# Spectral slots: two sets of result banks, and four banks instead of six for the filtered inputs

## The chip, the cores and the metric

The kernel runs on 1 core of one Trainium2 chip. Its time is device microseconds of one execution; the kernel before took 3167.96 us in the median of three runs (3166.44, 3167.96 and 3173.08). Beside them one execution was taken with the hardware profiler; that one took 3164.15 us.

## The reference, cut to what matters

The program is a four-layer network on an image of 2 x 128 channels x 64 x 64: neighbourhood attention, a convolutional attention, then linear attention with a spectral filter bank, then causal attention with a mixture of experts. The change lies in the spectral filter bank alone, which the reference computes with Fourier transforms:

```python
def _stu_conv(phi, u, n):
    Vf = jnp.fft.rfft(phi, n=n, axis=0)
    Uf_p = jnp.fft.rfft(u, n=n, axis=1)
    Uf_m = jnp.fft.rfft(u * sgn3, n=n, axis=1)
    U_plus = jnp.fft.irfft(Vf[None, :, :, None] * Uf_p[:, :, None, :], n=n, axis=1)[:, :sl]
    ...
    return (U_plus, U_minus)

def _compute_spectral(u, sigma, phi, Mpp, Mpm):
    U_plus, U_minus = _stu_conv(phi, u, PADDED_SL)
    s = sigma ** SIGMA_POW
    out = jnp.einsum('btkd,k,kde->bte', U_plus, s, Mpp)
    out = out + jnp.einsum('btkd,k,kde->bte', U_minus, s, Mpm)
    return out
```

So each of 16 filters (k) is applied along the 4096 positions of each of 128 channels and 2 batches, and the filtered inputs are then mixed over channels with a 128 x 128 matrix for each filter, once for the plain and once for the sign-alternating input, and summed over the filters.

## The kernel before, in words

The filter bank runs as three stages, one after the other, with a barrier of all engines between them (`spectral_bank`). `spectral_inputs` transforms blocks of 64 positions into 64 frequency slots; `spectral_slots` filters and mixes every slot; `spectral_outputs` transforms back. Only `spectral_slots` is changed.

In `spectral_slots` the work goes by *chunks*: one slot with four of its sixteen filters, so 4 chunks for a slot and 256 in all. Two slots form a *pair* (32 pairs, 8 chunks each); the two chunks of a pair with the same four filters form a *group* (128 groups).

- **Filtering** (`convolve(n)`, matmuls on line 1691): for each batch b, two halves of the array work on the two parities side by side. Each batch fills two PSUM banks of 512 columns, so a chunk fills four. Every product is made of three matmuls of split operands (high x low, low x high, high x high), which gives 12 matmuls or 6 side-by-side pairs for a chunk. The banks are the tiles `psV`, taken in a ring of `NPV`, six of them.
- **Splitting**: ScalarE copies each of the four banks into a rounded "high" part (line 1736, tile `sl_vh`), VectorE writes bank minus high as the "low" part (line 1754, `sl_vl`). VectorE's increment of `v_split` is what frees a bank: `convolve` waits for it before the first matmul of each batch, with a lead set by `NPV`.
- **Mixing** (`mix(g, part)`, line 1709): half a group, 24 matmuls or 12 side-by-side pairs. The contraction over 128 channels is cut in two halves of 64, each into its own bank, `psY[0]` and `psY[1]`. The four groups of a pair add into these two banks, so they hold a result only after eight mixing parts.
- **Results** (`outputs(p)`): ScalarE copies `psY[0]` to SBUF in two instructions (line 1729), VectorE adds `psY[1]` in two (line 1748, increments `y_out`), and SyncE stores the sum with four DMAs (line 1619).

TensorE's order is written out: chunks 0, 1 and 2 are filtered first, and then one mixing part and one chunk alternate; the chunk is three ahead. So between the last mixing part of pair p-1 and the first of pair p stands exactly one chunk, number 8p+2. The first mixing part of pair p waits for `y_out` of pair p-1, since it writes into the same two banks. ScalarE and VectorE take chunks in order, and do the results of pair p-1 after chunk 8p+1 (`at == 1`), that is ahead of chunk 8p+2. GpSimd splits filters and inputs (lines 1655 to 1667), two chunks of filters ahead; SyncE loads filters four chunks ahead and issues the store of pair p-1 at chunk 8p+4 of its own loop.

Of the kernel before, what the change touches and what calls it, by code (L numbers as in the profile page):

```python
# [15 lines left out]
ALU = mybir.AluOpType  # L16
# [1540 lines left out]
def spectral_slots(nc, T, G):  # L1557
# [4 lines left out]
    NPV, NFI, NFR, EARLY = 6, 2, 4, 8  # L1562
# [3 lines left out]
    with ExitStack() as ctx:  # L1566
# [9 lines left out]
        psY = [pb(f"sl_psY{i}", [128, CH]) for i in range(2)]  # L1576
# [9 lines left out]
        y_bank = lambda half, q: psY[half][:, q * 256:(q + 1) * 256].rearrange("p (m r) -> p m r", r=HALF)  # L1586
# [3 lines left out]
        with S.block() as block:  # L1590
# [87 lines left out]
            def _(e):  # L1678
# [17 lines left out]
                def mix(g, part):  # L1696
                    p, kc = divmod(g, KC)
                    if part == 0:
                        e.wait_ge(S["v_split"], 8 * (g + 1))
                        if kc == 0 and p >= 1:  # L1700
                            e.wait_ge(S["y_out"], 2 * p)
                    for k in range(part * KM, (part + 1) * KM):
                        for x in range(2):
                            right = [t[:, :, k, :].rearrange("p i (q x c) -> p q i x c", q=2, x=2)[:, :, :, x, :] for t in v[g % 2]]
                            left = [G[m][x][:, kc * KN + k, :] for m in ("Mh", "Ml")]
                            for z, (pl, pr) in enumerate(((0, 1), (1, 0), (0, 0))):
                                for half in range(2):
                                    rows = slice(half * R, (half + 1) * R)
                                    mm = e.matmul(psY[half][:, :], left[pl][rows, :], right[pr][rows],  # L1709
                                                  start=kc == 0 and k == 0 and x == 0 and z == 0,  # L1710
                                                  stop=kc == KC - 1 and k == KN - 1 and x == 1 and z == 2)
                    mm.then_inc(S["mixed_s"], 1)
# [10 lines left out]
            def _(e):  # L1723
                def outputs(p):
# [3 lines left out]
                    for q in range(2):  # L1728
                        e.activation(y_part(p, q), y_bank(0, q), ACT.Copy).then_inc(S["y_half"], 1)

                for n in range(CHUNKS):
# [6 lines left out]
                    if at == 1 and p >= 1:  # L1738
                        outputs(p - 1)
# [3 lines left out]
            def _(e):  # L1743
                def outputs(p):
                    for q in range(2):
                        e.wait_ge(S["y_half"], 2 * p + q + 1)
                        y = y_part(p, q)
                        e.tensor_tensor(y, y_bank(1, q), y, ALU.add).then_inc(S["y_out"], 1)

                for n in range(CHUNKS):  # L1750
# [5 lines left out]
                    if at == 1 and p >= 1:  # L1756
                        outputs(p - 1)
# [813 lines left out]
```

## Time and profile before

| | us |
|---|---|
| median of three runs | 3167.96 |
| the profiled execution | 3164.15 |
| its span, first to last instruction | 3162.4 |
| the stage of the spectral slots, first to last matmul | 1155.16 to about 2213.5 |
| TensorE busy over the span | 2886.2 |
| VectorE, ScalarE, GpSimd busy over the span | 1931.8, 1436.7, 1081.1 |

The stage is a third of the program. A timeline row gives the start in us from the beginning of the span, how long the merged instructions took together, the engine (PE is TensorE's matmuls, PEld its weight loads), the line of the kernel, the operation, out<-in by the program's names, the shape, the number of instructions merged, and in brackets the idle time of the engine before them with what ended it. Matmuls overlap in the array, so a matmul's own duration says little; the distance from one start to the next tells what TensorE needs for one.

### The profile page before, as it was taken

To read this page: it belongs to the slowest core of one execution; us is meant where nothing else is said; L and a number is where in the kernel's file an instruction comes from. 1 tells how busy PE (TensorE), PEld (TensorE's weight loads), DVE (VectorE), ACT (ScalarE), POOL (GpSimd) and SP (SyncE) were. 2 spreads that over 40 slices of the span, in tenths; PEclk is the share of its full clock that TensorE was granted. 3 is DMA by queue.
4 is the path that set the end of the run, shared out by engine and by line. 5 is a ranking of instruction groups with operands and counts; after the bars stand their busy time and mean duration, and the time that the engine had idled before them with its cause. 6 is when DMAs were issued, how large, how long until landed. Compare 5 with 4: busy or idle time off the path is not lost. (4 is left out here: it accounts for less than half of the span.)

```text
span 3162.4 us, 61588 instructions
## 1 busy us (share of the span) xinstructions
PE 2886.2 (91%) x23047; PEld 2268.1 (72%) x23047; DVE 1931.8 (61%) x3810; ACT 1436.7 (45%) x3075; POOL 1081.1 (34%) x1115
## 2 busy tenths in 40 slices
PE   5889999499976789999999999999779998999699
PEld 4667777234432559999999999899568887887455
DVE  5555567558844436666666666665457766775465
ACT  2545555221134225555555555554446675666200
POOL 3444444059914035555555555554100000000000
PEclk9999999699988799999999999999879999999699
DMA  7979784000003333444344443442200000000000
GB/s 165 176 171 181 159 182 113 6 9 1 1 3 117 127 75 80 87 84 88 80 86 88 83 89 79 87 88 54 64 7 1 1 1 1 1 1 1 8 24 30
DMA packets 419407, 213.43 MB, mean 67 GB/s; under 512 B 326260, under 2 KB 398604, under 8 KB 417324
## 3 DMA queue, kind: packets, MB, share of 16 engines
q1 hardware_dynamic: 401248, 199.32, 28.8%
q10 hardware_dynamic: 17868, 10.19, 1.7%
q8 instruction: 187, 3.06, 0.4%
q14 instruction: 104, 0.85, 0.1%
HBM read 177.82 MB, written 52.89 MB: 73 GB/s over the span
## 5 line engine op out<-in xcount | busy, mean ns | idle before, releaser
L1754 DVE TENSOR_TENSOR sl_vl_slot<-sl_psV_slot,sl_vh_slot 128x512 fp32r<-128x512 f32 x1024 | 635.7, 683 | 381.3 <-ACT sl_vh_slot L1736 379.4
L1736 ACT ACTIVATE sl_vh_slot<-sl_psV_slot 128x512 fp32r<-128x512 f32 x1024 | 529.6, 604 | 512.0 <-PE sl_psV_slot L1691 511.2
L1709 PE MATMUL sl_psY_slot<-sl_vl_slot,sp_Mh_sp 64*128 64x512 f32 x2048 | 430.8, 389 | 0.8 <-DVE sl_vl_slot L1754 0.3
L1709 PE MATMUL sl_psY_slot<-sl_vh_slot,sp_Mh_sp 64*128 64x512 f32 x2048 | 428.2, 386 | 0.0
L1709 PE MATMUL sl_psY_slot<-sl_vh_slot,sp_Ml_sp 64*128 64x512 f32 x2048 | 428.1, 386 | 0.0
L1667 POOL TENSOR_TENSOR sl_fl_slot<-sl_f_slot,sl_fh_slot 128x512 fp32r<-128x512 f32 x256 | 337.0, 1317 | 20.5
L1665 POOL CAST sl_fh_slot<-sl_f_slot 128x512 fp32r<-128x512 f32 x256 | 167.0, 652 | 450.9 <-PE sl_psV_slot L1691 449.5
L2150 DVE TENSOR_TENSOR ca_ptl_ca<-ca_psT_ca,ca_pth_ca 128x512 fp32r<-128x512 f32 (+1 forms) x272 | 183.8, 676 | 169.1 <-ACT ca_pth_ca L2087 169.1
L2087 ACT ACTIVATE ca_pth_ca<-ca_psT_ca 128x512 fp32r<-128x512 f32 (+1 forms) x272 | 159.0, 585 | 183.4 <-PE ca_psO_ca L87 180.1
L1709 PEld LDWEIGHTS sl_psY_slot<-sl_vl_slot,sp_Mh_sp 64*128 64x128 f32 x2048 | 221.0, 184 | 29.2 <-issue 12.8
L1709 PEld LDWEIGHTS sl_psY_slot<-sl_vh_slot,sp_Mh_sp 64*128 64x128 f32 x2048 | 220.9, 184 | 16.2
L1709 PEld LDWEIGHTS sl_psY_slot<-sl_vh_slot,sp_Ml_sp 64*128 64x128 f32 x2048 | 221.1, 184 | 15.5
L1691 PE MATMUL sl_psV_slot<-sl_fl_slot,sl_uh_slot 64*128 64x512 f32 x1024 | 215.1, 388 | 10.3 <-POOL sl_fl_slot L1667 10.2
L1691 PE MATMUL sl_psV_slot<-sl_fh_slot,sl_ul_slot 64*128 64x512 f32 x1024 | 214.8, 388 | 0.0
L1691 PE MATMUL sl_psV_slot<-sl_fh_slot,sl_uh_slot 64*128 64x512 f32 x1024 | 214.8, 388 | 0.0
L694 POOL TENSOR_TENSOR na_s_na<-na_s_na,na_nmax_na 128x400 f32<-128x400 f32 x128 | 109.4, 854 | 257.6 <-DVE na_nmax_na L574 239.9
L85 PE MATMUL ca_psO_ca<-ca_ptl_ca,ca_vh_ca 128*128 128x256 f32 (+1 forms) x546 | 176.9, 324 | 0.4 <-DVE ca_ptl_ca L2150 0.4
L2013 PE MATMUL ca_psT_ca<-ident,ca_s_ca 128*128 128x128 f32 x768 | 145.4, 276 | 29.8 <-DVE ca_ptl_ca L2150 14.9
L364 PE MATMUL na_psO_na<-na_v_na,na_pt_na 100*64 100x129 f32 x2048 | 141.9, 280 | 24.4 <-issue 24.4
L86 PE MATMUL ca_psO_ca<-ca_pth_ca,ca_vl_ca 128*128 128x256 f32 (+1 forms) x546 | 154.3, 283 | 0.0
L87 PE MATMUL ca_psO_ca<-ca_pth_ca,ca_vh_ca 128*128 128x256 f32 (+1 forms) x546 | 154.2, 282 | 0.0
L2078 ACT ACTIVATE ca_s_ca<-ca_s_ca,ca_nm_ca 128x512 f32<-128x512 f32 (+3 forms) x216 | 144.6, 670 | 20.3 <-DVE ca_nm_ca L2139 20.3
(396 smaller groups left out, 6142.6 us busy)
## 6 DMA issues: line engine op xcount, KB each, us to landing
sl_f_slot<-filt_hat SPq DMA_DIRECT2D x1024, 64.0 KB, 2.2
na_v_na<-na_windows SPq DMA_DIRECT2D x128, 390.0 KB
na_windows<-na_values SPq DMA_DIRECT2D x160, 113.8 KB, 7.3
na_values<-na_vo_na ACTq DMA_DIRECT2D x32, 260.0 KB, 9.0
u_hat<-fw_o_fwd SPq DMA_DIRECT2D x8, 1024.0 KB, 3.8
sl_u_slot<-u_hat SPq DMA_DIRECT2D x128, 64.0 KB, 2.2
y_hat<-sl_y_slot SPq DMA_DIRECT2D x128, 64.0 KB, 1.8
X<-in_x SPq DMA_DIRECT2D x8, 512.0 KB, 7.8
```

The source lines that it names most:

```text
L85: e.matmul(out, lh, rl, start=start, stop=False)
L86: e.matmul(out, ll, rh, start=False, stop=False)
L87: return e.matmul(out, lh, rh, start=False, stop=stop)
L1665: e.tensor_copy(high, raw).then_inc(S["f_high"], 1)
L1667: e.tensor_tensor(low, raw, high, ALU.subtract).then_inc(S["f_split"], 1)
L1691: mm = e.matmul(psV[(first + par) % NPV][:, :], u_in[u % 4][pu][rows, b, :], f_in[n % NFI][pf][rows, :], start=(x == 0), stop=(x == 2))
L1709: mm = e.matmul(psY[half][:, :], left[pl][rows, :], right[pr][rows], start=kc == 0 and k == 0 and x == 0 and z == 0, stop=kc == KC - 1 and ...
L1736: e.activation(v_out(0, n, q), bank(4 * n + q), ACT.Copy).then_inc(S["v_high"], 1)
L1754: e.tensor_tensor(v_out(1, n, q), bank(m), v_out(0, n, q), ALU.subtract).then_inc(S["v_split"], 1)
L2013: tr = e.transpose(psT[g % 2][:, at:at + 128], row(P, t, (2 * m + j) * 128, 128), T["ident"][:, :])
L2087: e.activation(pt[g % 2][0][:, 0:n], psT[g % 2][:, 0:n], ACT.Copy).then_inc(S["p_high"], 1)
L2150: e.tensor_tensor(pt[g % 2][1][:, 0:n], psT[g % 2][:, 0:n], pt[g % 2][0][:, 0:n], ALU.subtract).then_inc(S["p_low"], 1)
```

## The change

The results get two sets of two banks, `psY[p % 2][half]`, and the ring `psV` shrinks from six banks to four, so that all eight banks of PSUM remain in use. The first mixing part of pair p then waits for the results of pair p-2 in place of p-1 (and pair 1 no longer waits at all). ScalarE and VectorE do the results of pair p-1 after chunk 8p+2 in place of 8p+1. With `NPV` four, the first batch of chunk n waits until the first two banks of chunk n-1 are split, and the second batch until all four are; with six it was all of chunk n-2, and the first two banks of chunk n-1.

```diff
--- before.py
+++ after.py
@@ -1559,7 +1559,7 @@
 
     KC, KN = 4, NF // 4
     PAIRS, GROUPS, CHUNKS = SLOTS // 2, SLOTS // 2 * KC, SLOTS * KC
-    NPV, NFI, NFR, EARLY = 6, 2, 4, 8
+    NPV, NFI, NFR, EARLY = 4, 2, 4, 8
     HALF, KM = R // 2, KN // 2
     slot_of = lambda n: (n // (2 * KC) * 2 + n % 2, n // 2 % KC)
     last_chunk = lambda u: u // 2 * 2 * KC + 2 * (KC - 1) + u % 2
@@ -1573,7 +1573,7 @@
         v = [[sb(f"sl_v{p}{i}", [128, 2, KN, CH], F32R) for p in "hl"] for i in range(2)]
         y_sb = [sb(f"sl_y{i}", [128, 2 * B * 128]) for i in range(2)]
         psV = [pb(f"sl_psV{i}", [128, CH]) for i in range(NPV)]
-        psY = [pb(f"sl_psY{i}", [128, CH]) for i in range(2)]
+        psY = [[pb(f"sl_psY{i}{half}", [128, CH]) for half in range(2)] for i in range(2)]
         S = Stage(nc, ctx, [("u_loaded", 2), ("f_loaded", NFR), "u_high", "u_split", "f_high", "f_split", "v_in_psum_s",
                             "v_high", "v_split", "mixed_s", "y_half", "y_out", ("y_stored", 2), "y_early"])
 
@@ -1583,7 +1583,7 @@
             return bass.AP(v[n // 2 % 2][part], n % 2 * KN * CH + 128 * par + 64 * b,
                            [[2 * KN * CH, 128], [CH, KN], [384 - 256 * par, 2], [1, 64]])
 
-        y_bank = lambda half, q: psY[half][:, q * 256:(q + 1) * 256].rearrange("p (m r) -> p m r", r=HALF)
+        y_bank = lambda p, half, q: psY[p % 2][half][:, q * 256:(q + 1) * 256].rearrange("p (m r) -> p m r", r=HALF)
         y_part = lambda p, q: y_sb[p % 2][:, :].rearrange("p (m r q) -> p q m r", r=HALF, q=2)[:, q, :, :]
         bank = lambda m: psV[m % NPV][:, :].rearrange("p (k q c) -> p k q c", k=KN, q=2)
 
@@ -1697,8 +1697,8 @@
                     p, kc = divmod(g, KC)
                     if part == 0:
                         e.wait_ge(S["v_split"], 8 * (g + 1))
-                        if kc == 0 and p >= 1:
-                            e.wait_ge(S["y_out"], 2 * p)
+                        if kc == 0 and p >= 2:
+                            e.wait_ge(S["y_out"], 2 * (p - 1))
                     for k in range(part * KM, (part + 1) * KM):
                         for x in range(2):
                             right = [t[:, :, k, :].rearrange("p i (q x c) -> p q i x c", q=2, x=2)[:, :, :, x, :] for t in v[g % 2]]
@@ -1706,7 +1706,7 @@
                             for z, (pl, pr) in enumerate(((0, 1), (1, 0), (0, 0))):
                                 for half in range(2):
                                     rows = slice(half * R, (half + 1) * R)
-                                    mm = e.matmul(psY[half][:, :], left[pl][rows, :], right[pr][rows],
+                                    mm = e.matmul(psY[p % 2][half][:, :], left[pl][rows, :], right[pr][rows],
                                                   start=kc == 0 and k == 0 and x == 0 and z == 0,
                                                   stop=kc == KC - 1 and k == KN - 1 and x == 1 and z == 2)
                     mm.then_inc(S["mixed_s"], 1)
@@ -1726,7 +1726,7 @@
                     if p >= 2:
                         e.wait_ge(S["y_stored"][p % 2], 64 * (p // 2))
                     for q in range(2):
-                        e.activation(y_part(p, q), y_bank(0, q), ACT.Copy).then_inc(S["y_half"], 1)
+                        e.activation(y_part(p, q), y_bank(p, 0, q), ACT.Copy).then_inc(S["y_half"], 1)
 
                 for n in range(CHUNKS):
                     if n >= 4:
@@ -1735,7 +1735,7 @@
                         e.wait_ge(S["v_in_psum_s"], 4 * n + q + 1)
                         e.activation(v_out(0, n, q), bank(4 * n + q), ACT.Copy).then_inc(S["v_high"], 1)
                     p, at = divmod(n, 2 * KC)
-                    if at == 1 and p >= 1:
+                    if at == 2 and p >= 1:
                         outputs(p - 1)
                 outputs(PAIRS - 1)
 
@@ -1745,7 +1745,7 @@
                     for q in range(2):
                         e.wait_ge(S["y_half"], 2 * p + q + 1)
                         y = y_part(p, q)
-                        e.tensor_tensor(y, y_bank(1, q), y, ALU.add).then_inc(S["y_out"], 1)
+                        e.tensor_tensor(y, y_bank(p, 1, q), y, ALU.add).then_inc(S["y_out"], 1)
 
                 for n in range(CHUNKS):
                     for q in range(4):
@@ -1753,7 +1753,7 @@
                         e.wait_ge(S["v_high"], m + 1)
                         e.tensor_tensor(v_out(1, n, q), bank(m), v_out(0, n, q), ALU.subtract).then_inc(S["v_split"], 1)
                     p, at = divmod(n, 2 * KC)
-                    if at == 1 and p >= 1:
+                    if at == 2 and p >= 1:
                         outputs(p - 1)
                 outputs(PAIRS - 1)
```

On VectorE, at the end of pair 0 and the beginning of pair 1, this is the order before (`sl_vl0` and `sl_vl1` are the two buffers of low parts, `sl_psY1` is the second result bank):

```order
L1754 TENSOR_TENSOR sl_vl0_slot<-sl_psV2_slot,sl_vh0_slot 128x4x2x64
L1754 TENSOR_TENSOR sl_vl0_slot<-sl_psV3_slot,sl_vh0_slot 128x4x2x64
L1748 TENSOR_TENSOR sl_y0_slot<-sl_psY1_slot,sl_y0_slot 128x256 x2
L1754 TENSOR_TENSOR sl_vl1_slot<-sl_psV4_slot,sl_vh1_slot 128x4x2x64
L1754 TENSOR_TENSOR sl_vl1_slot<-sl_psV5_slot,sl_vh1_slot 128x4x2x64
```

And this is the order at the same place now (`sl_psY01` is the second bank of result set 0):

```order
L1754 TENSOR_TENSOR sl_vl0_slot<-sl_psV2_slot,sl_vh0_slot 128x4x2x64
L1754 TENSOR_TENSOR sl_vl0_slot<-sl_psV3_slot,sl_vh0_slot 128x4x2x64
L1754 TENSOR_TENSOR sl_vl1_slot<-sl_psV0_slot,sl_vh1_slot 128x4x2x64
L1754 TENSOR_TENSOR sl_vl1_slot<-sl_psV1_slot,sl_vh1_slot 128x4x2x64
L1754 TENSOR_TENSOR sl_vl1_slot<-sl_psV2_slot,sl_vh1_slot 128x4x2x64
L1754 TENSOR_TENSOR sl_vl1_slot<-sl_psV3_slot,sl_vh1_slot 128x4x2x64
L1748 TENSOR_TENSOR sl_y0_slot<-sl_psY01_slot,sl_y0_slot 128x256 x2
L1754 TENSOR_TENSOR sl_vl1_slot<-sl_psV0_slot,sl_vh1_slot 128x4x2x64
L1754 TENSOR_TENSOR sl_vl1_slot<-sl_psV1_slot,sl_vh1_slot 128x4x2x64
```

The two additions for the results moved behind the four subtractions of chunk 10, the first chunk whose low parts go to `sl_vl1` here, and the ring goes round after four banks. ScalarE's rows move in the same way; the rows of SyncE and GpSimd stand as they were.

On TensorE the order of the matmuls is the same, and the waits differ. Semaphores are reused between stages and are shown by their first owner's name: `row_head_done` and `bq_done` are here the filters' and inputs' splits, `bias_loaded1` is `v_split`, `w_loaded` is `y_out`. At the first batch of chunk 1:

```order
 L1691 MATMUL sl_psV_slot<-sl_fh_slot,sl_ul_slot 128x512 x2
 L1691 MATMUL sl_psV_slot<-sl_fh_slot,sl_uh_slot 128x512 x2
-L1691 MATMUL sl_psV_slot<-sl_fl_slot,sl_uh_slot 128x512 [waits row_head_done,bq_done]
+L1691 MATMUL sl_psV_slot<-sl_fl_slot,sl_uh_slot 128x512 [waits bias_loaded1,row_head_done,bq_done]
 L1691 MATMUL sl_psV_slot<-sl_fl_slot,sl_uh_slot 128x512
```

The first matmul of chunk 1 now also waits for splits of chunk 0. At the first mixing part of pair 1:

```order
@@ -2344,5 +2344,5 @@
 L1691 MATMUL sl_psV_slot<-sl_fh_slot,sl_ul_slot 128x512 x2
 L1691 MATMUL sl_psV_slot<-sl_fh_slot,sl_uh_slot 128x512 x2
-L1709 MATMUL sl_psY_slot<-sl_vl_slot,sp_Mh_sp 128x512 [waits w_loaded,bias_loaded1]
+L1709 MATMUL sl_psY_slot<-sl_vl_slot,sp_Mh_sp 128x512 [waits bias_loaded1]
```

The wait for the results is gone there; from pair 2 on it stands with a count lower by two.

## Rows read from the trace of the kernel before

**Rows 1.** The page's first lines: span, and TensorE's busy time.

```profile
span 3162.4 us, 61588 instructions
...
PE 2886.2 (91%) x23047; PEld 2268.1 (72%) x23047; DVE 1931.8 (61%) x3810; ACT 1436.7 (45%) x3075; POOL 1081.1 (34%) x1115
```

**Rows 2.** Busy time by engine, granted clock (PEclk), DMA share, in 100 us.

```profile
1200.00:1300.00 100.00, 99.95 (x877) 91.56 (x875) 63.00 (x104) 52.85 (x105) 54.77 (x62) 1.00 0.38 82
```

**Rows 3.** Timeline of chunks 3 to 5, columns as told above.

```profile
1166.13 0.39 PE L1691 MATMUL sl_psV_slot<-sl_fl_slot,sl_uh_slot 64*128 64x512 f32 x2
...
1171.10 2.48 DVE L1754 TENSOR_TENSOR sl_vl_slot<-sl_psV_slot,sl_vh_slot 128x512 fp32r<-128x512 f32 x4 [1.66 <-ACT sl_vh_slot L1736]
...
1173.61 0.39 PE L1691 MATMUL sl_psV_slot<-sl_fl_slot,sl_uh_slot 64*128 64x512 f32 x2
...
1174.07 0.19 PEld L1691 LDWEIGHTS sl_psV_slot<-sl_fl_slot,sl_uh_slot 64*128 64x128 f32 x2
1174.29 0.39 PE L1691 MATMUL sl_psV_slot<-sl_fl_slot,sl_uh_slot 64*128 64x512 f32 x2
...
1174.55 2.07 ACT L1736 ACTIVATE sl_vh_slot<-sl_psV_slot 128x512 fp32r<-128x512 f32 x4 [2.01 <-PE sl_psV_slot L1691]
...
1175.18 2.48 DVE L1754 TENSOR_TENSOR sl_vl_slot<-sl_psV_slot,sl_vh_slot 128x512 fp32r<-128x512 f32 x4 [1.60 <-ACT sl_vh_slot L1736]
```

**Rows 4.** Timeline where pair 2 begins: chunk 18, then the first mixing part.

```profile
1226.94 0.44 PE L1691 MATMUL sl_psV_slot<-sl_fl_slot,sl_uh_slot 64*128 64x512 f32 x2
...
1227.19 0.69 ACT L1729 ACTIVATE sl_y_slot<-sl_psY_slot 128x256 f32<-128x256 f32 x2 [1.33 <-PE sl_psY_slot L1709]
...
1227.63 0.76 DVE L1748 TENSOR_TENSOR sl_y_slot<-sl_psY_slot,sl_y_slot 128x256 f32<-128x256 f32 x2 [0.72 <-ACT sl_y_slot L1729]
...
1228.07 0.44 PE L1691 MATMUL sl_psV_slot<-sl_fh_slot,sl_uh_slot 64*128 64x512 f32 x2
1228.50 0.21 PEld L1709 LDWEIGHTS sl_psY_slot<-sl_vl_slot,sp_Mh_sp 64*128 64x128 f32 x2 [0.41 <-issue]
```

**Rows 5.** One line's instructions, L1691: min/median/max ns, first and last start.

```profile
L1691 PE MATMUL sl_psV_slot<-sl_fl_slot,sl_uh_slot x1024: 386/386/792, 1155.2 to 2204.3; 64*128 64x512 f32 x171
```

**Rows 6.** L1709: what ended TensorE's idle time before it (us, times).

```profile
  issue: 12.8, 31
```

**Rows 7.** Timeline of SyncE's queue at the same place: the store.

```profile
1232.56 2.00 SPq L1619 DMA_DIRECT2D y_hat<-sl_y_slot  x4
```

**Rows 8.** Timeline of the stage's beginning: chunks 0 to 2, first mixing part.

```profile
1155.16 0.80 PE L1691 MATMUL sl_psV_slot<-sl_fl_slot,sl_uh_slot 64*128 64x512 f32 x2 [10.23 <-POOL sl_fl_slot L1667]
...
1156.15 0.66 PE L1691 MATMUL sl_psV_slot<-sl_fh_slot,sl_uh_slot 64*128 64x512 f32 x2
...
1156.81 1.09 ACT L1736 ACTIVATE sl_vh_slot<-sl_psV_slot 128x512 fp32r<-128x512 f32 x2 [53.32 <-PE sl_psV_slot L1691]
...
1157.44 7.48 DVE L1754 TENSOR_TENSOR sl_vl_slot<-sl_psV_slot,sl_vh_slot 128x512 fp32r<-128x512 f32 x12 [11.72 <-ACT sl_vh_slot L1736]
1157.85 0.66 PE L1691 MATMUL sl_psV_slot<-sl_fl_slot,sl_uh_slot 64*128 64x512 f32 x2
...
1158.96 1.30 POOL L1667 TENSOR_TENSOR sl_fl_slot<-sl_f_slot,sl_fh_slot 128x512 fp32r<-128x512 f32 x1
...
1161.34 0.18 PEld L1691 LDWEIGHTS sl_psV_slot<-sl_fl_slot,sl_uh_slot 64*128 64x128 f32 x2 [0.47 <-DVE sl_vl_slot L1754]
...
1161.67 0.40 PE L1691 MATMUL sl_psV_slot<-sl_fh_slot,sl_ul_slot 64*128 64x512 f32 x2
...
1161.90 0.40 PE L1691 MATMUL sl_psV_slot<-sl_fh_slot,sl_uh_slot 64*128 64x512 f32 x2
...
1162.59 0.50 PE L1709 MATMUL sl_psY_slot<-sl_vl_slot,sp_Mh_sp 64*128 64x512 f32 x2 [0.28 <-DVE sl_vl_slot L1754]
```

**Rows 9.** Busy time by engine and granted clock at the stage's beginning.

```profile
1159.00:1160.00 1.00, 1.00 (x7) 0.79 (x6) 1.00 (x3) 0.81 (x3) 1.00 (x1) 0.50 0.65 117
1160.00:1161.00 1.00, 1.00 (x10) 0.51 (x6) 1.00 (x3) 0.84 (x2) 0.51 (x2) 0.80 0.51 140
```

## The prediction

> **What bounds the kernel now.** I read the page first: TensorE is busy 2886.2 of 3162.4 us [rows 1]. Then the busy times by stretch: inside the spectral slots TensorE shows 99.95 of 100 us at a granted clock of 1.00, the higher of its two levels (2.4 GHz), while VectorE has 63, GpSimd 55 and ScalarE 53 [rows 2]. So this stage runs at TensorE's pace, and only what delays matmuls counts. Busy time can't show such a delay, since matmuls overlap in the array and their recorded ends cover small gaps. The starts can. The second batch of chunk 3 starts at 1166.13 and that of chunk 5 at 1174.29, two chunks later: 4.08 us a chunk, of 6 filtering and 12 mixing pairs, or 0.227 us a pair [rows 3]. The same matmul of chunk 255 starts at 2204.3 [rows 5], 1038.2 us after chunk 3's; 252 chunks of 4.08 would take 1028.2. So 10.0 us are lost inside the steady stage.
>
> The timeline shows where. At the beginning of pair 2 the last filtering pair starts at 1228.07 and the next weight load only at 1228.50, 0.41 us of idle ahead of it. VectorE's two additions end at 1227.63 + 0.76 = 1228.39 [rows 4]. The row says "issue", but the program has the wait there (first mixing part on `y_out`), and 0.11 us from an end on VectorE to a start on TensorE is the usual kind of distance (0.16 below). There are 31 such gaps ahead of line 1709 [rows 6], one for each pair but the first. 10.0 / 31 = 0.32 us each.
>
> **What the change removes.** With a second set of banks, pair p waits for the results of pair p-2, which were done a whole pair, some 33 us, earlier. The gap closes at all 31 places. What is late next? The other wait of that mixing part is for the splits of chunk 8p+1, and VectorE finishes a chunk 4.05 us after its filtering began (1171.10 + 2.48 = 1173.58, chunk 4 having begun at 1173.61 - 4.08 = 1169.53) [rows 3]. The mixing starts 4.08 + 6 x 0.227 = 5.44 us after that beginning, 1.4 us later. So nothing takes its place: -10.0 us. It can't be more, as this is all that the stage loses after its start; if the gaps had another cause it would be 0.
>
> **What moves.** The results now come behind chunk 8p+2. From the chunk's first matmul (t = 0), ScalarE starts at 0.94 (1174.55 - 1173.61) and ends at 3.01 [rows 3]; its two copies take 0.69 [rows 4], to 3.70. VectorE works on the chunk from 1.57 to 4.05, and its two additions (0.76) go to 4.81. The next chunk comes to VectorE at 4.08 + 1.57 = 5.65. So the additions lie in an idle stretch of 1.60 us, which the row shows [rows 3], with 0.84 us to spare; ScalarE has more (next start 5.02). Behind VectorE's additions stand only the next chunk's subtractions. SyncE's store of four DMAs waits for the sums: it is issued at 1232.56 now [rows 7], 5.62 us after chunk 18 began at 1226.94 [rows 4], and the sums are there at 4.81 in future, so SyncE and the filter loads behind the store don't wait. GpSimd waits for none of it. Cost 0; without that idle stretch it would be up to 31 x 0.76 = 24 us.
>
> **What the smaller ring adds, in the steady state.** The second batch of chunk n now waits for all splits of chunk n-1. These end at 1173.58 for chunk 4; with 0.16 us to TensorE, at 1173.74. The second batch of chunk 5 loads weights at 1174.07 and starts at 1174.29 [rows 3]: 0.33 and 0.55 us to spare. The first batch needs two splits, ready at 1171.10 + 1.24 = 1172.34, for a start at 1173.61. Cost 0, from 0 to the price in the third rival.
>
> **What it adds at the beginning.** Here chunks 0, 1 and 2 are filtered one behind the other, and VectorE is the pace: twelve subtractions without a break from 1157.44, 7.48 us, 0.623 each [rows 8]. Of these, six are done at 1161.18 and TensorE resumes at 1161.34; eight at 1162.42 and mixing starts at 1162.59: 0.16 us from one to the other, twice [rows 8]. Chunk 1 began at 1157.85 without waiting for VectorE. Now its first batch waits for two subtractions: 1157.44 + 1.25 + 0.16 = 1158.85. Its third pair starts 0.99 us later (as 1155.16 to 1156.15), ScalarE 0.66 after that (1156.15 to 1156.81), VectorE 0.63 later still (1156.81 to 1157.44): 1161.13. Before, VectorE took this bank fifth in its row, at 1157.44 + 4 x 0.623 = 1159.93. So it stands idle for 1.2 us, and has chunk 1 done at 1161.13 + 2.49 = 1163.62. TensorE sees that at 1163.78, and only then starts the second batch of chunk 2, which stands ahead of the mixing in its queue and takes 0.79 us (1161.34 to 1161.90, and a pair more). Mixing starts at 1164.57 in place of 1162.59: +2.0 us. The filters of chunk 2 (1158.96 + 1.30 = 1160.26) are no longer what ends a wait. From chunk 3 on everything is as in rows 3.
>
> Bounds: at least the 1.2 us of VectorE's idle; a gain is excluded, since pair 0 never waited for results. Upwards the clock decides. It stood at 0.50 (1.2 GHz) from the first matmul at 1155.16 until about 1160.4 [rows 9], as the 0.80 of that row is the mean of 0.50 up to there and 1.00 after; TensorE had been idle for 10.23 us before [rows 8], and a pair takes 0.425 us in that time (1156.15 to 1157.85 for four). TensorE now pauses within these 5.25 us. If as long a stretch ran anew from the last wait, 1163.78, the clock would rise at 1169.0: mixing would start at 1163.78 + 0.99 + 0.43 = 1165.20, and the 3.8 us after would do the work of 2.0, together 2.6 + 1.8 = +4.4. I take 2.0, because only one pause of a microsecond is new, and the clock need not rise before 1163.8 for this value.
>
> **Sum.** -10.0 + 2.0 = -8.0 us. The profiled execution took 3164.15 us, so 3156.1. It lay 3.8 us under the median of the runs shown, 3167.96; the forecast for such a median is 3160.0, 0.25% faster.
>
> **Rivals.**
> - *The start costs more.* The clock stays low into the first mixing, +4.4: -5.6, 3162.4 us. For it: the pause falls into the low stretch [rows 8, 9]; against it: TensorE still works most of that time.
> - *The results push the chain.* If the additions, through a late ScalarE, delay the next chunk by all of their 0.76 us, its last split comes 4.05 + 0.76 = 4.81 us after its beginning, with 0.16 us to TensorE 4.97, and the second batch of the chunk after, which TensorE would start at 4.08 + 3 x 0.227 = 4.76, waits 0.21 us: 31 times, 6.5 us; 3166.5. Against it stand 0.84 us of room [rows 3].
> - *Slower: the ring of four is too short.* The place is the second batch of every chunk. If TensorE's queue must see the wait met more than 0.55 us ahead of the matmul to run on without a break, every chunk pays a resumption: 0.33 in place of 0.23 us (1161.34 to 1161.67, against 1161.67 to 1161.90), 252 x 0.10 = 25 us; -8 + 25 = +17, 3185. For it: the margin is thin. Against it: weights are loaded only 0.22 us ahead of a matmul [rows 3], and the first matmul of a batch follows the pair before without a break although waits stood there before as well.
> - *The clock swings with the ring.* If small pauses in every chunk brought the clock down for half the time, half of the chunks would take 18 x 0.425 = 7.65 us: 126 x 3.57 = 450 us more, 3610. The trace speaks against it, with 31 gaps [rows 6] and a clock of 1.00 [rows 2]. The Trainium skill has this as a rule (TensorE: Matmul & The Clock Gate, A second HAM failure mode: psum-queue depth-cycling): going round the PSUM banks in every iteration leaves TensorE short idles so often that its clock swings between the levels; the gaps of this kernel don't bear it out.
> - *It does not do what it says.* If the gap at a pair's beginning comes from something else than the results, it stays, and only the start's 2.0 us remain: 3170. Against it: the additions' end fits the gap's end to 0.11 us [rows 4].
>
> **How the numbers follow.** Forecast 62%, dearer start 24%, pushed chain 4%, short ring 4%, swinging clock 1%, gap that stays 5%. A measurement of this kernel can tell about 0.2%, 6.3 us, from no change: the runs shown lie 6.6 us apart. The forecast is 1.7 us beyond that, and a median of few runs moves by 2 or 3, so a fourth of its chance goes to "same", and a part of the dearer start's to "faster". That gives faster 0.60, same 0.35, slower 0.05. The range takes in the forecast with the smallest cost at the start and the spread of the median (3155) and goes up past the dearer start to near the pushed chain (3166).
>
> **What would show it.** Right: from chunk 3 to chunk 255 the starts lie 252 x 4.08 = 1028 us apart; no idle ahead of line 1709 at the pairs; copies and additions directly behind a chunk's own, ending nobody's wait; first mixing about 9.4 us after the first matmul in place of 7.43, with a break of VectorE of about 1.2 us there. Wrong: chunk distances over 4.08, waits of line 1691 on VectorE in the steady stage, a granted clock under 1.00 in it, gaps that stay at the pairs, or a first mixing 11 us and more after the first matmul.

## The result

The changed kernel took 3155.03 us in the median of 11 runs (3150.56 to 3159.10). The kernel before, taken in turn with it, took 3163.40 us (3158.61 to 3173.08, 11 runs). The ratio is 0.9972, with a 95% interval from 0.9963 to 0.9980: faster by 0.28%, some 6 to 12 us. The profiled execution took 3155.52 us, 8.6 us less than that of before.

The page after begins like this, and answers to [rows 1]:

```profile
span 3153.7 us, 61587 instructions
...
PE 2879.9 (91%) x23047; PEld 2343.9 (74%) x23047; DVE 1930.1 (61%) x3810; ACT 1433.4 (45%) x3075; POOL 1080.7 (34%) x1115
```

Inside the stage TensorE still has all of a 100 us stretch, now without the 0.05 us at the pairs, and at the same clock as [rows 2] (the columns are the length of the stretch, the busy time of PE, PEld, VectorE, ScalarE and GpSimd, the granted clock, the share and the GB/s of the DMA engines):

```profile
1200.00:1300.00 100.00, 100.00 (x886) 100.00 (x884) 62.82 (x105) 52.04 (x105) 54.01 (x61) 1.00 0.39 81
```

At the place of [rows 4], where pair 2 begins, the first mixing pair of the kernel before stands in the timeline as follows; its last filtering pair started at 1228.07:

```profile
1228.53 0.50 PE L1709 MATMUL sl_psY_slot<-sl_vl_slot,sp_Mh_sp 64*128 64x512 f32 x2
```

The same place looks like this now (rows of the weight loads, GpSimd and SyncE left out by "..."):

```profile
1229.11 0.45 PE L1691 MATMUL sl_psV_slot<-sl_fl_slot,sl_uh_slot 64*128 64x512 f32 x2
...
1230.04 2.07 ACT L1736 ACTIVATE sl_vh_slot<-sl_psV_slot 128x512 fp32r<-128x512 f32 x4 [2.01 <-PE sl_psV_slot L1691]
1230.24 0.45 PE L1691 MATMUL sl_psV_slot<-sl_fh_slot,sl_uh_slot 64*128 64x512 f32 x2
...
1230.47 0.45 PE L1709 MATMUL sl_psY_slot<-sl_vl_slot,sp_Mh_sp 64*128 64x512 f32 x2
...
1230.68 2.48 DVE L1754 TENSOR_TENSOR sl_vl_slot<-sl_psV_slot,sl_vh_slot 128x512 fp32r<-128x512 f32 x4 [1.59 <-ACT sl_vh_slot L1736]
...
1231.97 0.73 ACT L1729 ACTIVATE sl_y_slot<-sl_psY_slot 128x256 f32<-128x256 f32 x2
...
1233.08 0.75 DVE L1748 TENSOR_TENSOR sl_y_slot<-sl_psY_slot,sl_y_slot 128x256 f32<-128x256 f32 x2
...
1234.76 1.89 DVE L1754 TENSOR_TENSOR sl_vl_slot<-sl_psV_slot,sl_vh_slot 128x512 fp32r<-128x512 f32 x3 [0.93 <-ACT sl_vh_slot L1736]
```

Chunk 18 starts at 1229.11. Its last filtering pair starts at 1230.24 and the first mixing pair at 1230.47, 0.23 us later, where 0.46 lay before (1228.07 to 1228.53). ScalarE's copies come behind the chunk's own four, at 1231.97, and VectorE's additions behind its own four, from 1233.08 to 1233.83; the next chunk reaches VectorE at 1234.76 after 0.93 us of idle. The prediction had put these at 0.84 us. The results go through a hole in VectorE's work, and nobody waits for them.

The first and last starts of the filtering line, against [rows 5]:

```profile
L1691 PE MATMUL sl_psV_slot<-sl_fl_slot,sl_uh_slot x1024: 386/386/793, 1154.0 to 2196.8; 64*128 64x512 f32 x171
```

Chunk 3's second batch, 3 pairs after its start at 1167.91 (below), starts at 1168.59; the last at 2196.8: 1028.2 us, which is 252 x 4.08 with nothing over, where 10.0 were over before. And of the idle times ahead of the mixing line [rows 6] only this is left:

```profile
  DVE sl_vl_slot L1754: 0.2, 1
```

The beginning of the stage, which answers to [rows 8], is what became slower:

```profile
1154.04 0.79 PE L1691 MATMUL sl_psV_slot<-sl_fl_slot,sl_uh_slot 64*128 64x512 f32 x2 [10.04 <-POOL sl_fl_slot L1667]
...
1156.32 2.57 DVE L1754 TENSOR_TENSOR sl_vl_slot<-sl_psV_slot,sl_vh_slot 128x512 fp32r<-128x512 f32 x4 [11.53 <-ACT sl_vh_slot L1736]
...
1157.75 0.80 PE L1691 MATMUL sl_psV_slot<-sl_fl_slot,sl_uh_slot 64*128 64x512 f32 x2 [0.79 <-DVE sl_vl_slot L1754]
...
1160.04 2.57 DVE L1754 TENSOR_TENSOR sl_vl_slot<-sl_psV_slot,sl_vh_slot 128x512 fp32r<-128x512 f32 x4 [1.15 <-ACT sl_vh_slot L1736]
...
1161.47 0.80 PE L1691 MATMUL sl_psV_slot<-sl_fl_slot,sl_uh_slot 64*128 64x512 f32 x2 [0.79 <-DVE sl_vl_slot L1754]
...
1162.89 0.66 PE L1691 MATMUL sl_psV_slot<-sl_fl_slot,sl_uh_slot 64*128 64x512 f32 x2
...
1164.17 0.66 PE L1709 MATMUL sl_psY_slot<-sl_vl_slot,sp_Mh_sp 64*128 64x512 f32 x2
...
1166.30 0.43 PE L1709 MATMUL sl_psY_slot<-sl_vh_slot,sp_Mh_sp 64*128 64x512 f32 x2
...
1167.91 0.44 PE L1691 MATMUL sl_psV_slot<-sl_fl_slot,sl_uh_slot 64*128 64x512 f32 x2
```

Chunk 1 starts 3.71 us after chunk 0 (before: 2.69) and chunk 2 another 3.72 later. VectorE's row of twelve subtractions is now broken into pieces of four, at 1156.32, 1160.04 and later. The first mixing starts at 1164.17, 10.13 us after the first matmul (before: 7.43), and chunk 3 at 1167.91, 13.87 us after it. Before, chunk 3's second batch was at 1166.13 [rows 3], so its first at 1165.45, 10.29 us after the first matmul. So the beginning costs 3.6 us. The granted clock, in the columns of [rows 9], says why that is more than the waits:

```profile
1160.00:1161.00 1.00, 0.68 (x4) 0.00 (x0) 0.96 (x2) 0.81 (x3) 0.17 (x1) 0.50 0.50 120
...
1166.00:1167.00 1.00, 1.00 (x10) 0.88 (x8) 0.33 (x1) 0.00 (x0) 0.58 (x1) 0.84 0.25 52
```

The clock stands at 0.50 (1.2 GHz) until about 1166.3, 12.3 us after the first matmul; before it rose after 5.3 us. The first three chunks and five of the twelve pairs of the first mixing part run at the low level.

So the stage gains 10.0 and loses 3.6, net 6.4 us, while the two profiled executions differ by 8.6. The missing 2.2 us lie outside the stage: in the work ahead of it and behind it, whose code is the same. The experiments take up both points.

### The profile page after: what moved, and what is told of

Same layout as the page of the kernel before. It is cut to its first block and busy times, and to the rows that moved or that the text cites. A ratio compares the mean times of both kernels' runs of the same rounds, so it can differ in the third digit from the quotient of the medians.

```text
span 3153.7 us, 61587 instructions
## 1 busy us (share of the span) xinstructions
PE 2879.9 (91%) x23047; PEld 2343.9 (74%) x23047; DVE 1930.1 (61%) x3810; ACT 1433.4 (45%) x3075; POOL 1080.7 (34%) x1115
## 5 line engine op out<-in xcount | busy, mean ns | idle before, releaser
L1709 PE MATMUL sl_psY_slot<-sl_vl_slot,sp_Mh_sp 64*128 64x512 f32 x2048 | 460.2, 387 | 0.0
L1709 PE MATMUL sl_psY_slot<-sl_vh_slot,sp_Ml_sp 64*128 64x512 f32 x2048 | 459.9, 386 | 0.0
L1709 PE MATMUL sl_psY_slot<-sl_vh_slot,sp_Mh_sp 64*128 64x512 f32 x2048 | 459.8, 386 | 0.0
L1709 PEld LDWEIGHTS sl_psY_slot<-sl_vh_slot,sp_Mh_sp 64*128 64x128 f32 x2048 | 253.0, 184 | 0.5
L1709 PEld LDWEIGHTS sl_psY_slot<-sl_vl_slot,sp_Mh_sp 64*128 64x128 f32 x2048 | 252.8, 184 | 0.7 <-DVE sl_vl_slot L1754 0.2
L1709 PEld LDWEIGHTS sl_psY_slot<-sl_vh_slot,sp_Ml_sp 64*128 64x128 f32 x2048 | 253.0, 184 | 0.4
L1691 PE MATMUL sl_psV_slot<-sl_fl_slot,sl_uh_slot 64*128 64x512 f32 x1024 | 231.8, 390 | 11.6 <-POOL sl_fl_slot L1667 10.0
L1691 PE MATMUL sl_psV_slot<-sl_fh_slot,sl_uh_slot 64*128 64x512 f32 x1024 | 231.3, 389 | 0.0
L1691 PE MATMUL sl_psV_slot<-sl_fh_slot,sl_ul_slot 64*128 64x512 f32 x1024 | 231.3, 389 | 0.0
```

What stands on the lines that cost most here:

```text
L1691: mm = e.matmul(psV[(first + par) % NPV][:, :], u_in[u % 4][pu][rows, b, :], f_in[n % NFI][pf][rows, :], start=(x == 0), stop=(x == 2))
L1709: mm = e.matmul(psY[p % 2][half][:, :], left[pl][rows, :], right[pr][rows], start=kc == 0 and k == 0 and x == 0 and z == 0, stop=kc == KC ...
```

## The experiments

In what follows "filter length" is the distance from the first to the last start in the row of the filtering line that is shown above (before: 2204.3 - 1155.2 = 1049.1; after: 2196.8 - 1154.0 = 1042.8). "Rest" is the span less this length. Both come from one profile for each kernel; the median and ratio come from the timed runs, in which the kernel before was run in turn. "Chunk 3" is its start counted from the first matmul of chunk 0.

| kernel | filter length | chunk 3 | rest | median us | ratio to before (95%) |
|---|---|---|---|---|---|
| before | 1049.1 | 10.29 | 2113.3 | 3163.40 | |
| changed | 1042.8 | 13.87 | 2110.9 | 3155.03 | 0.9972 (0.9963 to 0.9980) |
| before again | 1049.0 | 10.23 | 2107.2 | 3161.24 | 0.9995 (0.9984 to 1.0006) |
| changed again | 1042.7 | 13.78 | 2115.5 | 3156.06 | 0.9975 (0.9964 to 0.9986) |
| ring of four alone | 1052.4 | 13.48 | 2114.1 | 3166.19 | 1.0003 (0.9991 to 1.0014) |
| six banks at the start | 1039.2 | 10.32 | 2116.8 | 3153.95 | 0.9962 (0.9948 to 0.9976) |
| results ahead of the chunk | 1042.8 | 13.93 | 2110.6 | 3158.40 | 0.9985 (0.9976 to 0.9994) |
| old wait, late results | 1206.0 | 13.51 | 2106.4 | 3314.2, one run | |
| unused pairs ahead | 1041.8 | 12.94 | 2112.8 | 3157.14 | 0.9984 (0.9972 to 0.9996) |
| unused pairs, six banks | 1038.3 | 9.47 | 2116.5 | 3153.06 | 0.9964 (0.9951 to 0.9977) |
| unused pairs in the pauses | 1039.6 | 10.72 | 2086.9 | 3126.07 | 0.9968 (0.9956 to 0.9979) |

The last kernel ran on another chip, where the kernel before took 3136.01 us; only its ratio and its stage are comparable. In the first four kernels that were run after the result the kernel before had a median of 3164.13 (29 runs), in the next four 3163.06 (23 runs).

### Is the rest of the gain real? Both kernels once more

The kernel before and the changed one, as they are.

> The kernel before once more, for a second profile of it. Theory A (the changed kernel's loss of 8 to 9 us is the stage's 6.5 and the rest is scatter of the other stages): the stage of the spectral slots shows the same distances as in the first profile, first to last matmul 1058.3 us, within 0.5, while the time outside it differs from the first profile's by 1 to 3 us. Theory B (the change also shortens what lies outside the stage): the time outside agrees with the first profile of before within 0.5 us and is some 2 us longer than in the changed kernel.

> The changed kernel once more. Theory A: first to last matmul of the stage 1051.9 us within 1 us (252 chunk distances of 4.08, and a beginning of 13.9 us from the first matmul to chunk 3, in which the clock rises at a time of its own); outside the stage 1 to 3 us of scatter; ratio to before 0.998, -6.5 us. Theory B (more than the stage became faster): ratio 0.997 or below again, with the time outside the stage again about 2 us under that of before.

The filter lengths repeat within 0.2 us: 1049.0 and 1042.7. The rest does not: 2107.2 for before, where it was 2113.3, and 2115.5 for the changed kernel, where it was 2110.9. Now the changed kernel has the longer one, by 8.3 us. Over the ten profiles other than that on the other chip the rest goes from 2106.4 to 2116.8, with no order by kernel. So the 2.2 us that the first two profiles showed outside the stage say nothing. Theory A holds for the profiles, with a scatter of 4.6 and 6.1 us where 1 to 3 were expected. On the times it isn't settled: both ratios (0.9972 and 0.9975, 7 to 9 us) lie a little beyond the stage's 6.4 us, which would be 0.9980, and both intervals reach it, the first just. The unchanged kernel, run again, has 0.9995 against itself.

### The two parts of the change: the ring alone

```diff
-    NPV, NFI, NFR, EARLY = 6, 2, 4, 8
+    NPV, NFI, NFR, EARLY = 4, 2, 4, 8
```

on the kernel before, and nothing else.

> The kernel before with a ring of four banks for the filtered inputs and nothing else changed: one set of results, results done where they were. Theory A (the set of results closes the gaps, the ring only costs at the beginning, and both are independent): the 31 gaps of 0.32 us stay, 10.0 us, and chunk 3 begins 13.9 us after the first matmul in place of 10.3; so +3.6 us against before, about 1.001. Rival (the smaller ring also binds where the results come between two chunks): chunk distances at the pairs over 4.40, and more than +5 us.

The filtering row and what ended the idle times ahead of the mixing line:

```profile
L1691 PE MATMUL sl_psV_slot<-sl_fl_slot,sl_uh_slot x1024: 386/386/793, 1157.7 to 2210.1; 64*128 64x512 f32 x171
```

```profile
  issue: 12.7, 31
```

The 31 gaps are there, as in [rows 6], and the chunk distances at the pairs are 4.37 to 4.43 (4.35 to 4.44 in the kernel before). The filter length grew by 3.3 us (1052.4 against 1049.1), all at the beginning (chunk 3 at 13.48 in place of 10.29). So the smaller ring costs 3.2 us once and nothing afterwards, and the second set of results is what closes the gaps. The ratio, 1.0003 with an interval up to 1.0014, neither shows nor excludes a cost of 0.1%.

### Where the results are done

The changed kernel with `at == 1` in ScalarE's and VectorE's loops again.

> The changed kernel with the results done ahead of chunk 8p+2 again, as before the change; two sets of results and the ring of four stay. Theory A (the second set alone closes the gaps; where the results are done costs nothing either way, since VectorE ends the additions about 0.1 us before the chunk's first subtraction could start): all chunk distances 4.08, first to last matmul 1051.8 us within 0.5, ratio to before 0.9975. Rival (the later place is needed with the ring of four): chunk distances at the pairs of 4.1 to 4.4, up to 10 us back.

Every chunk distance is 4.08 again and the filter length 1042.8, as in the changed kernel. The move of the results to behind the chunk neither costs nor brings anything; the second set of banks does all of it. The ratio here, 0.9985, against 0.9972 and 0.9975 for a stage of the same length, shows once more how far the rest of the program moves a median of ten runs.

### The wait itself, made larger

The changed kernel, but the mixing waits for the pair before again:

```diff
-                        if kc == 0 and p >= 2:
-                            e.wait_ge(S["y_out"], 2 * (p - 1))
+                        if kc == 0 and p >= 1:
+                            e.wait_ge(S["y_out"], 2 * p)
```

> The changed kernel, but the first mixing part of a pair waits for the results of the pair before again, although these are now done after chunk 8p+2. Theory A (the gap is the wait for the results and nothing else): the additions end 4.81 us after the chunk's first matmul and the mixing could start at 1.36; with 0.11 us to TensorE each of 31 gaps is 3.56 us, first to last matmul 1051.8 + 110 = 1162 us, if the clock stays high. Rival (the gap has another cause): 1052 us, or 1062 with the gaps of before.

One of its pairs in the timeline (line, operation and idle time as above):

```profile
1231.78 0.41 PE L1691 MATMUL sl_psV_slot<-sl_fh_slot,sl_uh_slot 64*128 64x512 f32 x2
...
1233.50 0.72 ACT L1729 ACTIVATE sl_y_slot<-sl_psY_slot 128x256 f32<-128x256 f32 x2
1234.61 0.74 DVE L1748 TENSOR_TENSOR sl_y_slot<-sl_psY_slot,sl_y_slot 128x256 f32<-128x256 f32 x2
...
1235.51 0.50 PE L1709 MATMUL sl_psY_slot<-sl_vl_slot,sp_Mh_sp 64*128 64x512 f32 x2 [3.32 <-DVE sl_y_slot L1748]
```

The additions end at 1235.35 and the mixing starts at 1235.51. From 1231.78 to 1235.51 are 3.73 us where 0.23 belong, and with the slower second pair that makes the 3.6 us expected: the gap is the wait for the results. Now the profile also names it, in the second line, which is the matmuls'; the first is that of their weight loads, which sit idle through the same pauses:

```profile
  DVE sl_vl_slot L1754: 115.2, 32
  DVE sl_y_slot L1748: 102.7, 31
```

But the stage grew by 163 us and not by 110. The clock in the microseconds after this pause:

```profile
1235.00:1236.00 1.00, 0.49 (x4) 0.51 (x6) 0.36 (x2) 0.00 (x0) 0.00 (x0) 1.00 0.34 76
1236.00:1237.00 1.00, 1.00 (x9) 0.94 (x7) 0.00 (x0) 0.00 (x0) 0.00 (x0) 0.65 0.63 129
...
1239.00:1240.00 1.00, 1.00 (x10) 0.91 (x8) 0.00 (x0) 0.00 (x0) 0.00 (x0) 0.65 0.03 6
```

Here it is still 1.00 when TensorE resumes, falls to 0.50 at about 1236.3, which makes 0.65 in the mean of that microsecond, and is back at about 1239.7. At all 31 pairs the clock falls, but not always at this point: in 12 of them it falls 0.2 to 1.2 us after TensorE resumes, in the other 19 it has fallen already, as at pair 5, whose mixing starts at 1349.05:

```profile
1349.00:1350.00 1.00, 0.95 (x4) 0.89 (x6) 0.00 (x0) 0.00 (x0) 0.00 (x0) 0.50 0.52 118
```

So the chunk distance at a pair is 9.2 us in the median, not 7.6: behind a pause of 3.3 us the low level costs another 1.6 us in the median (1.4 to 2.5). The gaps of 0.3 us in the kernel before never did this: its clock is 1.00 throughout from 1165 to 2200 us.

### The beginning: six banks for three chunks

The second set of result banks is idle until pair 1. So the changed kernel can go round six banks at first and round four later, with the waits counted accordingly:

```diff
+        ring = psV + psY[1]
+        v_bank = lambda m: ring[m % 6] if m < 12 else psV[m % NPV]
+        freed = lambda m: 0 if m < 6 else m - 5 if m < 12 else m - 5 if m < 16 else m - 3
...
-                        if first + 1 >= NPV:
-                            e.wait_ge(S["v_split"], first + 2 - NPV)
+                        if freed(first + 1):
+                            e.wait_ge(S["v_split"], freed(first + 1))
```

> The changed kernel, but the first three chunks go round six banks: the four of the ring and the second set of result banks, which nobody needs before pair 1. Theory A (the changed kernel pays 3.6 us at the beginning because chunk 1 waits for VectorE, which also keeps the clock low longer): chunk 3 begins 10.3 us after the first matmul as in before, the clock rises about 5.3 us after the first matmul, all later chunk distances are 4.08: first to last matmul 1048.3 us, -10.0 against before and -3.6 against the changed kernel; ratio 0.9965 or so. Rival (the clock rises at a time of its own, whatever the beginning does): chunk 3 begins somewhere from 10 to 13 us, and the gain over the changed kernel is under 2 us.

```profile
1158.71 0.79 PE L1694 MATMUL sl_psV_slot<-sl_fl_slot,sl_uh_slot 64*128 64x512 f32 x2 [10.13 <-POOL sl_fl_slot L1670]
...
1161.41 0.66 PE L1694 MATMUL sl_psY_slot<-sl_fl_slot,sl_uh_slot 64*128 64x512 f32 x2
...
1163.97 0.51 PE L1694 MATMUL sl_psV_slot<-sl_fl_slot,sl_uh_slot 64*128 64x512 f32 x2
...
1164.32 0.40 PE L1694 MATMUL sl_psV_slot<-sl_fh_slot,sl_ul_slot 64*128 64x512 f32 x2
...
1166.18 0.50 PE L1712 MATMUL sl_psY_slot<-sl_vl_slot,sp_Mh_sp 64*128 64x512 f32 x2 [0.31 <-DVE sl_vl_slot L1757]
...
1169.03 0.39 PE L1694 MATMUL sl_psV_slot<-sl_fl_slot,sl_uh_slot 64*128 64x512 f32 x2
```

Chunk 1 starts 2.70 us after chunk 0, into the result banks (`sl_psY`); the pairs turn from 0.43 to 0.23 us after 1163.97, 5.3 us from the first matmul; mixing starts after 7.47 and chunk 3 after 10.32 us. This is the beginning of the kernel before, and the rest of the stage is that of the changed one: filter length 1039.2, 9.9 us under before and 3.6 under the changed kernel. The ratio is 0.9962 (0.9948 to 0.9976).

### How much of the beginning is the clock

First, 32 pairs of unused matmuls between the stage's start and chunk 0, to keep the clock up:

```diff
+                for _ in range(32):
+                    for half in range(2):
+                        rows = slice(half * R, (half + 1) * R)
+                        e.matmul(psY[1][half][:, :], G["Mh"][0][rows, 0, :], G["Mh"][0][rows, 0:KN, :].rearrange("p k e -> p (k e)"),
+                                 start=True, stop=True)
                 for n in range(3):
                     convolve(n)
```

> The changed kernel with 32 pairs of matmuls (operands that are not used, into the second set of result banks, which are cleared later) in TensorE's idle time ahead of the first chunk; these products enter nothing. Theory A (of the 3.6 us at the beginning a part is the low clock, and the rest the waits): the granted clock is 1.00 from the first chunk on, chunk 1 begins 3.1 us after chunk 0 in place of 3.7, the first mixing 8.2 us and chunk 3 10.9 us after the first matmul of chunk 0 in place of 13.8; -3 us against the changed kernel. Rival (the loss is the chain of waits alone): chunk 3 at 13 us or more although the clock is high.

```profile
1147.00 7.56 PE L1717 MATMUL sl_psY_slot<-sp_Mh_sp 64*128 64x512 f32 x64 [1.56 <-PEq L70]
...
1156.51 0.50 PE L1691 MATMUL sl_psV_slot<-sl_fl_slot,sl_uh_slot 64*128 64x512 f32 x2 [1.94 <-POOL sl_fl_slot L1667]
...
1169.45 0.43 PE L1691 MATMUL sl_psV_slot<-sl_fl_slot,sl_uh_slot 64*128 64x512 f32 x2
```

```profile
1156.00:1157.00 1.00, 0.49 (x4) 0.51 (x6) 0.00 (x0) 0.00 (x0) 0.48 (x2) 1.00 0.71 152
...
1158.00:1159.00 1.00, 0.90 (x5) 0.18 (x2) 0.78 (x2) 0.81 (x3) 0.90 (x1) 0.50 0.45 104
```

This missed. The clock was at 1.00 when chunk 0 began, after a pause of 1.94 us, and then fell at about 1157.2, within chunk 0, and stayed low through the next pauses. Chunk 3 came at 12.94, 0.9 us earlier than in the changed kernel, not 3. The kernel doesn't tell the two theories apart, as its condition (a high clock) wasn't met. The same pairs with six banks, whose beginning has shorter pauses:

> Both additions together: six banks for the first three chunks, and the 32 unused pairs ahead of them. Theory A: VectorE's row of subtractions is the pace, eight of them done 6.7 us after the first matmul, mixing at 6.8 and chunk 3 at 9.5 us in place of 10.3 with six banks alone; first to last filtering and mixing matmul 1047.6 us, ratio to before 0.996. Rival (the unused matmuls hold up something at the beginning, the filters' first loads or the first chunk itself): first matmul of chunk 0 later after the stage's first load than the 8.5 us of the changed kernel, and no gain over six banks alone.

```profile
1157.87 0.50 PE L1694 MATMUL sl_psV_slot<-sl_fl_slot,sl_uh_slot 64*128 64x512 f32 x2 [1.75 <-POOL sl_fl_slot L1670]
...
1164.48 0.50 PE L1712 MATMUL sl_psY_slot<-sl_vl_slot,sp_Mh_sp 64*128 64x512 f32 x2 [0.22 <-DVE sl_vl_slot L1762]
...
1167.34 0.39 PE L1694 MATMUL sl_psV_slot<-sl_fl_slot,sl_uh_slot 64*128 64x512 f32 x2
```

```profile
1157.00:1168.00 11.00, 8.73 (x66) 6.35 (x68) 7.34 (x12) 6.20 (x12) 9.27 (x11) 1.00 0.60 125
```

Mixing after 6.61 us and chunk 3 after 9.47, as expected, at a clock of 1.00 all along, although TensorE paused for 1.75 us ahead of chunk 0. The time did not follow: 0.9964, where six banks alone have 0.9962. A difference of 0.9 us is below what these runs can tell, but the trace also shows what the rival named. This is the stage's first load, here and then with six banks alone:

```profile
1148.54 2.41 SPq L1601 DMA_DIRECT2D sl_u_slot<-u_hat  x4
```

```profile
1150.11 2.41 SPq L1601 DMA_DIRECT2D sl_u_slot<-u_hat  x4
```

Chunk 0 starts 9.33 us after the first load (1157.87 - 1148.54) in place of 8.60 (1158.71 - 1150.11). So 0.7 of the 0.9 us are lost again ahead of the first matmul, where the column "chunk 3" does not count them. In the eight profiles without unused pairs this stretch takes 8.5 to 8.7 us, in the three with them 9.3 to 9.6 (the next one, on the other chip, among them); what in it is held up is not shown. Last, the ring of four with unused pairs also in the pauses after chunk 0 and chunk 1:

```diff
+                unused(38)
                 for n in range(3):
                     convolve(n)
+                    if n < 2:
+                        unused(6 if n == 0 else 4)
```

> The changed kernel (ring of four from the start) with unused pairs of matmuls not only ahead of chunk 0 (38) but also in the pauses after chunk 0 (6) and after chunk 1 (4), so that TensorE hardly stops while it waits for VectorE; they enter nothing. Theory A (of the 3.6 us at the beginning the chain of waits is under 1 us and the low clock that its pauses prolong is the rest): the clock stays at 1.00, chunk 1 begins 3.1, the first mixing 8.2 and chunk 3 10.9 us after the first matmul of chunk 0, against 13.8 in the changed kernel and 10.3 before; 1049 us from the first to the last matmul of filtering and mixing. Rival (the chain of waits costs most of it whatever the clock does): chunk 3 at 12.5 us or later with the clock at 1.00.

```profile
1127.92 0.50 PE L1691 MATMUL sl_psV_slot<-sl_fl_slot,sl_uh_slot 64*128 64x512 f32 x2 [0.67 <-POOL sl_fl_slot L1667]
...
1130.95 0.49 PE L1691 MATMUL sl_psV_slot<-sl_fl_slot,sl_uh_slot 64*128 64x512 f32 x2
...
1135.90 0.39 PE L1709 MATMUL sl_psY_slot<-sl_vl_slot,sp_Mh_sp 64*128 64x512 f32 x2
...
1138.63 0.39 PE L1691 MATMUL sl_psV_slot<-sl_fl_slot,sl_uh_slot 64*128 64x512 f32 x2
```

```profile
1127.00:1139.00 12.00, 10.98 (x87) 8.09 (x86) 7.45 (x12) 6.42 (x12) 9.55 (x11) 1.00 0.54 124
```

The waits are all there: chunk 1 starts 3.03 us after chunk 0 and mixing 7.98 after it. But the clock is 1.00 throughout, and chunk 3 comes at 10.72. With the clock up, the ring of four costs 10.72 - 9.47 = 1.25 us against six banks; as the kernels stand it costs 3.6. So of these 3.6 us some 1.3 are the chain of waits itself, and 2.3 the clock that its pauses keep low. The pause theory held; the share that I gave the waits, under 1 us, was a little small. Which of the pauses matters is not separated: this kernel also shortens the one ahead of chunk 0, from 1.94 to 0.67 us.

## Why the prediction was right or wrong

- **The gaps at the pairs, -10.0 us: right.** 10.0 us were over 252 x 4.08 before and 0.0 are now; the ring alone keeps them, and the old wait with late results makes them 3.6 us each, as computed.
- **What moves, 0: right.** The additions fit into VectorE's idle time (0.93 us left, 0.84 forecast), the store is still issued 5.62 us after chunk 18's start (1234.73 - 1229.11), and the old place of the results gives the same filter length.
- **The ring of four in the steady state, 0: right.** No chunk distance over 4.08. The rival of a resumption in every chunk has fallen, and so has that of a swinging clock: the granted clock in the stage is 1.00, as it was. The rule named there (the Trainium skill, TensorE: Matmul & The Clock Gate, A second HAM failure mode: psum-queue depth-cycling) that short idles from going round the banks make the clock swing, does not show in the steady stage here, where TensorE does not wait for the ring. The kernel with the old wait shows a swing, but with pauses of 3.3 us that come from the wait for the results.
- **The beginning, +2.0 us: the term that was mis-sized; it is 3.6.** The chain of waits was followed rightly to chunk 2 (chunk 1 at 3.69 us after the first matmul, measured 3.71; the second batch of chunk 2 at 8.62, measured 8.85). The last of these is not the wait that the prediction had there: VectorE's splits of chunk 1 end at 1162.61 (1160.04 + 2.57), 8.57 us after the first matmul, and the batch starts at 1162.89 because the three pairs ahead of it take 0.43 us each and more (1161.47 to 1162.89). What failed is the sentence that the clock need not rise before 1163.8. I took chunk 2's second batch at the higher level, and the mixing after it too. The clock stayed low until 12.3 us after the first matmul. By that the last three pairs of chunk 2 and the first five of the mixing took 0.43 us each. The reason given for the 2.0, that only one pause of a microsecond is new, was wrong as well: TensorE paused twice, ahead of chunk 1 and ahead of chunk 2 (0.79 us of idle at 1157.75 and again at 1161.47, above). The second pause follows from the prediction's own chain, since chunk 2's first batch has to wait for two splits of chunk 1 (1161.13 + 1.25 + 0.16, 7.38 us after the first matmul; measured 7.43), but it was passed over. So the cost lies nearer to the rival of the dearer start, which I gave 24%, with 4.4 us as its bound.
- **The sum against the runs: the step from the profiled execution to the median failed.** -8.0 us were added to 3164.15 and then 3.8 us put on top, because the three runs shown had a median of 3167.96. Eleven runs of the same kernel have 3163.40, and 29 others 3164.13: the profiled execution lay where the kernel lies, and the three runs lay high. The forecast of 3160.0, with 3155 as the low end of its range, is therefore only 0.11% under the kernel before, while 0.28% was measured. Without that correction it would have been 3156.1, against 3155.03. That this number comes so near is partly luck, since the stage itself gave 6.4 us and not 8.0.
- **Still open:** whether the 1.5 to 2.5 us between the stage's gain and the two measured ratios are anything. The three kernels with a stage of 1042.7 to 1042.8 us (changed, changed again, results ahead of the chunk) have 0.9972, 0.9975 and 0.9985, on both sides of the 0.9980 that the stage gives, so scatter is enough to explain them. But the rest of the program moves by 10 us from one execution to the next in the profiles, which would have to be averaged over many more runs to settle it.

## What to carry to other kernels

A handover between two stages of a pipeline is best priced on the starts of the bound engine: count the steady distance, subtract it from the whole, and compare the remainder with the gaps, since busy time hides them. When banks are taken from one ring for another, follow the first rounds one by one: there the ring is the whole lead, and the pauses of TensorE that it made here also kept the clock low, which nearly tripled the price. Banks that are idle at the start can be lent to the ring for these first rounds. And a forecast of a few tenths of a per cent should be tied to many runs, or given as a difference, not to the median of three.

## What the runs showed of the hardware

- A pause of 3.3 us of TensorE, repeated every 38 to 39 us, lowered the clock each of 31 times: from 1.00 to 0.50, during the pause in 19 of them and up to 1.2 us after the resumption in 12, and back to 1.00 well before the next pair. A pause of 1.94 us ahead of chunk 0 was followed by a fall too, 0.7 us into the chunk; one of 1.75 us, with six banks, was not. Gaps of 0.3 us were never followed by one.
- With pauses of about 1 us between the first three chunks the first pair at the high level's pace started 11.4 to 12.3 us after the first matmul (the two profiles of the changed kernel, the ring alone, the results ahead of the chunk, the old wait), against 4.4 to 5.3 us where the chunks ran closely (the two profiles of before, six banks at the start).
- The same program's rest differed by up to 10 us between executions, and was some 20 to 30 us shorter on another chip (2086.9), while the length of the stage studied here repeated within 0.2 us and a chunk took the same 4.08 us on both chips.
- With unused matmuls running ahead of it, chunk 0 began 9.3 to 9.6 us after the stage's first load, against 8.5 to 8.7 in the eight profiles without; what is held up there is not shown.
